# GpSimd's low halves moved behind the graph's softmax, weight maxima taken one period earlier, older batches' projections moved behind the last head scores

### Which function is being tuned?

```python
def _L0_gnn_ref(feature, graph, weight, wq, wk):
    output = feature @ weight
    alpha = einsum('bno,bmo->bnm', feature @ wq, feature @ wk)
    alpha = maximum(alpha, 0.0) * (graph != 0)
    alpha = softmax(alpha, axis=1)
    return einsum('bnm,bmo->bno', alpha, output)

def _L0_ffn_ref(token_inputs, Wg, Wq, Wk, Wv, Wo):        # 16 heads of 32
    gate = sigmoid((token_inputs @ Wg)[..., 0])
    _, idx = top_k(gate, N // 2)
    attn_in = take_along_axis(token_inputs, idx[..., None], axis=1)
    ...                                                   # q, k, v by heads
    attn = softmax(scores / sqrt(dh), axis=-1)
    o = einsum('bhqk,bkhd->bqhd', attn, v).reshape(B, C, D) @ Wo
    out = zeros_like(token_inputs)
    return out.at[arange(B)[:, None], idx].set(o * gate_sel[..., None])

x = x + _L0_gnn_ref(_layernorm(x), adj, weight, wq, wk)
x = x + _L0_ffn_ref(_layernorm(x), Wg, Wq, Wk, Wv, Wo)
```

### What does the change do?

GpSimd's list is put in another order: the low halves of o_s and of the first group of e_s go behind alpha_lo and behind xn_s's low halves; the other three groups of e_s go behind the second normalisation (xn2_ready). ScalarE's high halves and the SP queue's transposes are put in an order that goes with it. In the first four periods each weight's maximum is taken one period earlier, and some of the weights' low halves change their engine. In the last two periods the projections of older batches go behind the head scores, and a third buffer `picked` is added. The work computed stays the same.

```diff
@@ SP queue, period
-                if late:
-                    turn_o(h)
-                if turned:
-                    turn_e(f, 0)
-                    turn_e(f, 1)
                 if nxt:
                     turn_x(0, t, (t + 1) % 2, xn_hi_ready)
                     turn_x(1, t, (t + 1) % 2, xn_lo_ready)
+                if late and t < BATCHES:
+                    turn_o(h)
+                if turned:
+                    turn_e(f, 0)
...
                 if turned:
-                    turn_e(f, 2)
-                    turn_e(f, 3)
+                    for i in range(1, GROUPS):
+                        turn_e(f, i)
+                if t >= BATCHES:
+                    turn_o(h)
@@ GpSimd, period
-                if late:
-                    pool.wait_ge(o_hi_ready, h + 1)
-                    pool.tensor_tensor(o_s[1][:, :], o_norm[:, :, :].rearrange("p h d -> p (h d)"), o_s[0][:, :],
-                                       ALU.subtract).then_inc(o_lo_ready, 1)
-                if tail and not final(t):
-                    e_low(f, 0)
-                    if gnn:
-                        pool.wait_ge(alpha_lo_ready, g * TC + TC)
-                    for i in range(1, GROUPS):
-                        e_low(f, i)
+                if gnn and not first(t):
+                    pool.wait_ge(alpha_lo_ready, g * TC + TC)
                 if nxt:
-                    if not first(t):
-                        pool.wait_ge(alpha_lo_ready, g * TC + TC)
...
                     for c in range(TC):
                         pool.wait_ge(xn_hi_ready, g * TC + c + 1)
                         pool.tensor_tensor(xn_s[1][:, c, :], xn[:, c, :], xn_s[0][:, c, :], ALU.subtract)\
                             .then_inc(xn_lo_ready, 1)
...
+                if late and gnn:
+                    output_low()
+                if tail and gnn:
+                    e_low(f, 0)
                 if gnn:
                     inverse_std(1, g, moments2_ready, var2_ready, rstd2_ready)
...
+                if tail and gnn:
+                    pool.wait_ge(xn2_ready, g * TC + TC)
+                    for i in range(1, GROUPS):
+                        e_low(f, i)
@@ ScalarE, period
+                if nxt and not first(t) and not second(t):
+                    xn_high(0)
                 if gnn:
                     high(y[0][:, 1, :], ps_y[1][:, :], y_psum, g * TC + 2, y_hi_ready)
...
-                if tail and not final(t):
-                    e_high(f, 2)
-                    e_high(f, 3)
                 if nxt and not first(t):
-                    xn_high()
+                    xn_high(1)
+                if tail and gnn:
+                    for i in range(1, GROUPS):
+                        e_high(f, i)
@@ VectorE, period (the maxima of weights 3 to 6, here 4 and 5 of them)
                 if second(t):
-                    weight_maximum(4)
-                    weight_tops(3)
                     weight_scales(3)
...
+                if second(t):
+                    weight_maximum(5)
+                    weight_low(4)
...
+                if first(t):
+                    weight_scales(2)
+                    weight_maximum(4)
@@ TensorE, period
-                if draining(t):
-                    pe.wait_ge(o_sum_ready, h * 2 + 2)
-                    pe.wait_ge(o_t_loaded, h * 16 + 16)
-                    project(ps_proj).then_inc(proj_psum, 1)
...
-                if draining(t):
-                    pe.wait_ge(gated_ready, h + 1)
-                    attention_output(f)
                 if attn:
                     head_scores()
                 if draining(t):
+                    pe.wait_ge(o_sum_ready, h * 2 + 2)
+                    attention_output(f)
+                    pe.wait_ge(o_t_loaded, h * 16 + 16)
+                    project(ps_proj_drain).then_inc(proj_psum, 1)
                     values(buf_a)
                 if final(t):
                     transpose_exponentials(0)
                     transpose_exponentials(1)
-                    pe.wait_ge(o_t_loaded, h * 16 + 16)
-                    project(ps_proj_drain).then_inc(proj_psum, 1)
...
                     attend_group(3).then_inc(o_psum, 2)
+                    pe.wait_ge(gated_ready, h)
+                    pe.wait_ge(o_t_loaded, h * 16 + 16)
+                    project(ps_proj_drain).then_inc(proj_psum, 1)
```

More of the change, by code:

```diff
@@ L109, in gnn_then_routed_attention @@
         gate_out = [sb(f"gate_out{i}", [P, 1]) for i in range(2)]
-        picked = [sb(f"picked{i}", [P, 2]) for i in range(2)]
+        picked = [sb(f"picked{i}", [P, 2]) for i in range(3)]
         picked_z = [p[:, 0:1] for p in picked]
@@ L312, in third, with fourth @@
             return isinstance(t, int) and t == 2
+        def fourth(t):
+            return isinstance(t, int) and t == 3
         def draining(t):
@@ L380, in turn_picked, with load_picked @@
                     .then_inc(sel_t_loaded[b % 2], 16)
-            def load_picked(b):
-                if b > 1:
+            def load_picked(b, buf):
+                if b > 1 and buf == b % 2:
                     sp.wait_ge(gated_added[b % 2], b // 2 * 16)
-                sp.dma_start(picked[b % 2][:, :], route[b % 2][0:PICKED, DIM:ROW])\
+                sp.dma_start(picked[buf][:, :], route[b % 2][0:PICKED, DIM:ROW])\
                     .then_inc(picked_loaded[b % 2], 16)
@@ L391, in period @@
                     turn_picked(t - 1)
+                if t == BATCHES:
+                    load_picked(t - 1, 2)
                 if gnn and t + 2 < BATCHES:
@@ L394, in period @@
                     load_adj(t + 2, t % 2)
-                if late:
+                if nxt:
+                    turn_x(0, t, (t + 1) % 2, xn_hi_ready)
+                    turn_x(1, t, (t + 1) % 2, xn_lo_ready)
+                if late and t < BATCHES:
                     turn_o(h)
@@ L398, in period @@
                     turn_e(f, 0)
-                    turn_e(f, 1)
-                if nxt:
-                    turn_x(0, t, (t + 1) % 2, xn_hi_ready)
-                    turn_x(1, t, (t + 1) % 2, xn_lo_ready)
                 if gnn:
@@ L407, in period @@
                         load_x(t + 2, t % 2)
-                if 0 <= f < BATCHES:
-                    load_picked(f)
+                if 0 <= f < BATCHES - 2:
+                    load_picked(f, f % 2)
                 if turned:
-                    turn_e(f, 2)
-                    turn_e(f, 3)
+                    for i in range(1, GROUPS):
+                        turn_e(f, i)
+                if t >= BATCHES:
+                    turn_o(h)
+                if t == BATCHES:
+                    load_picked(f, f % 2)
             for t in range(BATCHES + 2):
@@ L466, in period, with outputs_normalised @@
                     inverse_std(0, g + 1, moments1_ready, var1_ready, rstd1_ready)
-                if late:
+                if second(t):
+                    weight_low(3)
+                def outputs_normalised():
                     for i in range(2):
@@ L473, in period, with output_low @@
                             ALU.mult).then_inc(o_norm_ready, 1)
+                def output_low():
+                    pool.wait_ge(o_hi_ready, h + 1)
+                    pool.tensor_tensor(o_s[1][:, :], o_norm[:, :, :].rearrange("p h d -> p (h d)"), o_s[0][:, :],
+                                       ALU.subtract).then_inc(o_lo_ready, 1)
+                if late:
+                    outputs_normalised()
+                if draining(t):
+                    for i in range(GROUPS):
+                        e_low(f, i)
+                if late and not gnn:
+                    output_low()
                 if past:
@@ L481, in period @@
                         pool.wait_ge(picked_row_ready, p * 2)
-                    pool.tensor_tensor(picked_row[buf][:, :], picked_id[buf], first_row[:, :], ALU.add)\
+                    id_buf = 2 if isinstance(p, int) and p == BATCHES - 1 else buf
+                    pool.tensor_tensor(picked_row[buf][:, :], picked_id[id_buf], first_row[:, :], ALU.add)\
                         .then_inc(picked_row_ready, 1)
@@ L509, in period @@
                             .then_inc(xn_lo_ready, 1)
-                if first(t):
-                    pool.wait_ge(alpha_lo_ready, TC)
-                    weight_low(3)
+                if late and gnn:
+                    output_low()
+                if tail and gnn:
+                    e_low(f, 0)
                 if gnn:
                     inverse_std(1, g, moments2_ready, var2_ready, rstd2_ready)
+                if second(t):
+                    pool.wait_ge(xn2_ready, g * TC + TC)
+                    weight_low(5)
+                if tail and gnn:
+                    pool.wait_ge(xn2_ready, g * TC + TC)
+                    for i in range(1, GROUPS):
+                        e_low(f, i)
+                if gnn:
                     if tail:
@@ L548, in scale_weight, with scaled_weight_high @@
```

(158 more changed lines are left out.)

3 lines of the change are left out of this document (removed).

### Where does the old version spend its time?

How to read it: one execution, slowest core, us unless ns; L and a number is a source line. 1 busy time by engine, 2 the same in 40 slices (tenths; PEclk the granted TensorE clock), 3 DMA queues, 4 the chain that set the end, 5 groups by cost and what they waited for, 6 DMA issues and landing times.

```text
span 1074.9 us, 26720 instructions
## 1 busy us (share of the span) xinstructions
PE 954.6 (89%) x10006; PEld 657.0 (61%) x10006; DVE 843.9 (79%) x1930; ACT 589.5 (55%) x1771; POOL 484.7 (45%) x617
## 2 busy tenths in 40 slices
PE   8768899999999999999999999999999999999754
PEld 4445676666667666666666666666666666666432
DVE  7768788888887888888878888888788888886722
ACT  2335565566665555666655556666555566655541
POOL 1333244555444454554444545544445455444431
PEclk9989899999999999999999999999999999999986
DMA  8323366756664666556646665566566655665542
GB/s 312 100 78 90 99 149 148 138 132 118 143 147 120 153 146 137 126 119 143 147 122 153 146 137 122 122 143 147 122 155 145 138 121 123 142 140 104 107 69 30
DMA packets 307370, 140.68 MB, mean 131 GB/s; under 512 B 270848, under 2 KB 279040, under 8 KB 307328
## 3 DMA queue, kind: packets, MB, share of 16 engines
q1 hardware_dynamic: 297024, 113.84, 47.4%
q0 software_dynamic: 9728, 25.24, 10.3%
q10 hardware_dynamic: 576, 1.05, 0.3%
HBM read 32.80 MB, written 42.01 MB: 70 GB/s over the span
## 4 chain that ended last, share of the span: by engine, by line
PE 67%; DVE 21%; issue 5%; ACT 4%; POOL 1%; POOLq 0%; DMA 0%; DVEq 0%; ACTq 0%; SPq 0%
PE bank L1030 60%; DVE al_bias L922 8%; ACT al_exp L655 3%; PE bank L1165 2%; DVE al_relu L919 2%; DVE alpha_lo L712 2%; DVE al_masked L913 2%; DVE y_lo L710 2%; PE bank L1133 2%; DVE alpha_hi L937 2%; PE bank L1057 1%; PE bank L1135 1%; PE bank L1126 1%; DVE w_max L720 1%; DVE al_rec L934 0%
## 5 line engine op out<-in xcount | busy, mean ns | idle before, releaser
L577 ACT ACTIVATE e<-bank,s_bias,unscale 128x128 f32<-128x128 f32 x512 | 228.5, 488 | 40.1 <-DVE s_bias L837 40.1
L460 POOL TENSOR_TENSOR e_s<-e,e_s 128x512 f16<-128x512 f32 x124 | 156.7, 1288 | 97.6 <-DVE alpha_lo L712 94.2
L1030 PE MATMUL bank<-sel_t,w_hi 128*128 128x128 f16 x2048 | 157.3, 220 | 0.3 <-DVE w_bound L746 0.3
L1030 PEld LDWEIGHTS bank<-sel_t,w_hi 128*128 128x128 f16 x2048 | 127.3, 98 | 7.4 <-DVE w_bound L746 0.3
L577 ACT ACTIVATION_READ_ACCUMULATOR e<-bank,s_bias,unscale 128x1 f32 x512 | 120.4, 235 | 0.0
L536 ACT ACTIVATE q_t_hi<-bank 128x512 f16<-128x512 f32 x32 | 19.1, 597 | 157.1 <-PE bank L1030 157.1
L520 POOL TENSOR_TENSOR rank_row<-rank_int,route_base 128x2 int32<-128x2 int32 x32 | 6.3, 197 | 208.6 <-DVE routed_row L710 181.6
L1030 PE MATMUL bank<-sel_t,w_lo 128*128 128x128 f16 x1024 | 99.7, 220 | 0.0
L1030 PE MATMUL bank<-y_hi,alpha_hi 128*128 128x512 f16 x128 | 41.2, 406 | 63.3 <-DVE y_lo L710 63.2
L833 DVE TENSOR_REDUCE s_max<-bank 128x4 f32<-128x512 f32 x128 | 87.5, 683 | 0.0
L1030 PE MATMUL bank<-w_hi,o_t 128*128 128x512 f16 x256 | 69.4, 396 | 19.7 <-DMA o_t<-o_s 19.0
(11 more groups left out here) (146 smaller groups left out, 2342.3 us busy)
## 6 DMA issues: line engine op xcount, KB each, us to landing
x_in<-in_x SPq DMA_DIRECT2D x32, 512.0 KB, 4.8
out<-x_mid SPq DMA_DIRECT2D x32, 512.0 KB, 3.3
adj_in<-in_adj_t SPq DMA_DIRECT2D x32, 256.0 KB, 2.7
e_t<-e_s SPq DMA_TRANSPOSE x124
w_raw<-in_gnn_wk_t ACTq DMA_DIRECT2D x4, 256.0 KB, 5.4
w_raw<-in_gnn_wq_t SPq DMA_DIRECT2D x4, 256.0 KB, 4.7
w_raw<-in_gnn_w SPq DMA_DIRECT2D x1, 1024.0 KB, 10.8
w_raw<-in_wq SPq DMA_DIRECT2D x1, 1024.0 KB, 11.5
```

What stands on the lines that cost most here:

```text
L460: pool.tensor_tensor(e_s[1][:, i, :], e[:, i, :, :].rearrange("p k n -> p (k n)"), e_s[0][:, i, :], ALU.subtract).then_inc(e_lo_ready, 1)
L577: last = act.activation(e[:, i, j, :], ps_scores[i][:, j * P:j * P + P], ACT.Exp, bias=s_bias[:, h:h + 1], scale=unscale_scores, accum_out ...
L1030: last = pe.matmul(dst, lhs(l, k), rhs(r, k), start=(n == 0 and k == 0), stop=(n == 2 and k == steps - 1))
```

### How fast was the old version?

| | us |
|---|---|
| median of 3 runs | 1078.64 |
| the profiled execution's own time | 1076.67 |
| its span in the profile | 1074.9 |
| TensorE busy (matmuls) | 954.6 (89%) |
| VectorE busy | 843.9 (79%) |
| ScalarE busy | 589.5 (55%) |
| GpSimd busy | 484.7 (45%) |

### What did the forecast say?

The prediction took TensorE to bound the steady period once its wait for y_lo was gone. From 1078.6 us it subtracted 57 (steady periods), 8 (start) and 12 (end), giving about 1002 us, range 986 to 1022.

### Did it help?

The kernel now needs 8.3% less time.

| | before | after |
|---|---|---|
| median, us | 1078.35 (1076.07 to 1081.17, 4 runs) | 989.2 (988.49 to 989.77, 4 runs) |
| ratio to before | | 0.917, 95% interval 0.9154 to 0.9186 |
| span in the profile, us | 1074.9 | 986.7 |
| TensorE busy, us | 954.6 (89%) | 940.2 (95%) |
| GpSimd busy, us | 484.7 (45%) | 509.1 (52%) |

The kernel became 89 us faster, at the low end of the predicted 986 to 1022 us.

The account below looks back on a forecast made before the run.

Parts of the forecast that it names:

- main term: Steady periods: with both GpSimd subtractions behind alpha_lo, al_bias falls to about 0.25 us; removed y_lo waits return 57 us.
- TensorE would become the limit of the period: Steady periods: the chain to y_lo shortens by 2.7 us, more than TensorE's 2.1 us idle, so TensorE limits.
- the moved work would fit: GpSimd behind alpha_lo: four to five operations of 1.1 to 1.7 us fit before second normalisation and projection, about 1 us spare.
- The steady gain: TensorE's waits for y_lo ahead of the graph's messages, 63.2 us in 30 periods: 57 us of them returned.
- The two smaller terms: Start and end of the kernel: about 8 us from weight maxima, 12 us from waits for the transposed o_t.
- The first periods: Start: weight maxima taken a period ahead, against low halves newly on VectorE, return about 8 of 12.0 us waits.
- The drain: End: projections moved behind the 19.0 us of waits for the transposed o_t return 12 us.
- The feared way to a slower end: Bunched low halves delay o_t, second normalisation or head scores 2.7 us in 30 periods: 81 us back, near 1083; slower 0.04.

### Why was the prediction right in its main term, and where its sizes were off?

**The main cause.** In each steady period VectorE's al_bias, an operation on 128x2 elements, was held until GpSimd had finished two subtractions, 2.97 us at the median in place of 0.23, and TensorE waited at the messages for y_lo, which follows from it. The change moves both subtractions behind alpha_lo. Putting only these two back into the changed kernel took 1058.65 us in place of 989.2, and putting back one of them 1023.22. Moving GpSimd's subtractions (with the order of the transposes) in the old kernel, and nothing else, took 1010.71 us in place of 1077.56: 67 of the 89 us, with the steady periods as fast as in the changed kernel. al_bias took 0.23, 1.91 and 3.02 us with none, one and two subtractions beside it, and ended with the last of them.

**That TensorE would become the limit of the period** was right: 732.53 us busy in 733.04 us of 26 periods.

**That the moved work would fit, with about 1 us to spare,** was right: GpSimd waits 1.31 us for the moments of the second normalisation after its bunch is done. It fits only because three of e_s's four groups go behind that normalisation: with them ahead of it the kernel took 1005.11 us.

**The steady gain, forecast at 57 us, was 69.0 us.** This is the term that was mis-sized, in two ways. Its 12 us are nearly the whole distance from the forecast of 1002 us to the measured 989.2, which lies 3 us inside the range. The two smaller terms missed in opposite directions, by 2.3 and 1.6 us, and that they nearly cancel is luck.

First, each idle stretch cost more than the 2.1 us that the list of waits shows. Of the 63.2 us that the forecast started from, 58.2 us in 27 waits stood in the steady periods, the rest in the first periods and the drain. Two rows of the old kernel's timeline (start, us, operation, idle before it):

```profile
535.03 1.03 PE L1030 MATMUL bank<-w_hi,sel_t 128*128 128x512 f16 x4
538.20 1.01 PE L1030 MATMUL bank<-y_hi,alpha_hi 128*128 128x512 f16 x2 [2.14 <-DVE y_lo L710]
```

The last four matmuls before the wait span 1.03 us and each is shown with 0.38 us, so they start every (1.03 - 0.38) / 3 = 0.22 us, and the next could have started at 535.03 + 4 x 0.22 = 535.9 us. It started at 538.20: 2.3 us were lost, not 2.14, since the modelled end of the last matmul covers the rest. That is 62 us in 27 periods, 4 us more than the list gives.

Second, TensorE's granted clock fell behind four of these idle stretches, in the 10 us from 322.16, 532.16, 752.16 and 962.16 us, and nowhere in the steady periods after the change. One of them by windows of the kernel before (the last three columns are granted clock, DMA share, GB/s):

```profile
536.00:537.00 1.00, 0.06 (x1) 0.00 (x0) 0.96 (x4) 1.00 (x3) 0.00 (x0) 1.00 1.33 252
537.00:538.00 1.00, 0.00 (x0) 0.00 (x0) 1.00 (x3) 1.00 (x3) 0.34 (x1) 1.00 0.68 142
538.00:539.00 1.00, 0.80 (x2) 0.28 (x3) 0.96 (x3) 0.94 (x2) 1.00 (x2) 0.57 0.00 0
539.00:540.00 1.00, 1.00 (x4) 0.43 (x3) 0.42 (x1) 0.00 (x0) 1.00 (x2) 0.50 0.00 0
```

After two idle microseconds the messages run at 0.50 of full speed, which is the lower level of 1.2 GHz. The period from 960.20 us, which has such a fall in it, takes 32.10 us where the one ahead of it took 30.46: 1.64 us. If the other three falls cost as much (an estimate), the four come to 6.6 us, and what is left of 69.0 is 62.4 us or 2.31 us in each of 27 periods, as the starts of the matmuls say. With both subtractions put back into the changed kernel, and waits of up to 2.3 us again, the clock fell behind three of the 27 stretches (0.84, 0.83 and 0.83 in the 10 us from 157.00, 437.00 and 747.00).

**The first periods, where each weight's maximum is taken a period earlier, were forecast at 8 us and gave 5.7 us.** TensorE's wait for weight maxima went from 12.0 to 0.3 us as expected, but low halves in their new places meet: in the second period one on GpSimd runs beside one on VectorE, and the next on GpSimd runs beside VectorE's z_junk. From the timeline after:

```profile
57.75 4.06 POOL L460 TENSOR_TENSOR w_lo<-w_raw,w_hi 128x2048 f16<-128x2048 f32 x1
...
78.55 4.45 POOL L460 TENSOR_TENSOR w_lo<-w_raw,w_hi 128x2048 f16<-128x2048 f32 x1 [1.12 <-DVE xn L814]
```
```profile
58.49 5.47 DVE L749 SCALAR_TENSOR_TENSOR w_lo<-w_raw,w_scale,w_hi 128x2048 f16<-128x2048 f32 x1
...
79.00 4.55 DVE L1023 SCALAR_TENSOR_TENSOR z_junk<-xn,gate_row 128x512 f16<-128x512 f32 x1
```

VectorE's low half took 2.35 us each time before, and z_junk 0.69 us at most: 3.1 and 3.9 us lost, and both stand in the chain that ended last (start, us, what):

```profile
58.58 5.38 DVE w_lo L749
...
78.39 5.17 DVE z_junk L1023 x4
```

The same hold that the change removes from the steady periods it makes anew in the second period. Behind the first of these two holds TensorE waits 3.9 us for w_diag, behind the second 3.4 us for z_junk. It also waits 3.6 us for xqk_t_lo in that period, which was not followed up. That moving these weights' low halves would get the time back was not tried.

**The drain, where older projections go behind the head scores, was forecast at 12 us and gave 13.6 us** (82.6 to 69.0). The 19.0 us of waits for the turned o_t are gone; among those that stand there instead are 2.0 us for sel_t and 3.1 us for e_t. Before the change the first of these waits lasted 11.32 us, and the eight matmuls behind it ran slower (1.87 us for four where others take 1.03). With only the steady order changed, the drain stayed at 82.3 us. The new orders of the first periods and of the drain were not run by themselves; their sizes are read from the time of each stage before and after.

**The feared way to a slower end**, bunched low halves that make the second normalisation late, is real but small: 16 us where the prediction set 81, and only with all four groups of e_s ahead of the normalisation.

### What carries over to other kernels?

An operation on two columns that takes 3 us is held, not slow: compare its fastest instance with its median, and look at which GpSimd operation ends when it ends. GpSimd's subtractions belong beside VectorE operations that they do not hold, here those with an input in PSUM and the statistics of x_mid. A single tensor input from SBUF is no assurance, as al_bias has only one and a scalar, so each move should be checked for the VectorE operation that it will meet next. An idle stretch of TensorE is worth its row in the list of waits, plus the modelled tail of the last matmul, plus the chance that the clock falls behind it.

### What did the runs show of the hardware?

- al_bias was held across two back-to-back GpSimd operations, not let in between them: it took 1.91 us with one subtraction ahead and 3.02 us with two.
- z_junk was let in between: the second z_junk of the steady period after starts at 508.11 beside three e_s subtractions, of which the first ends at 509.21 and the second at 510.76, and it ends at 509.75. Why the two differ was not tested.
- The VectorE operations that were held read and write SBUF only: al_bias, the weights' low half (two inputs in SBUF) and z_junk (two inputs in SBUF). In the steady period after, the second z_junk takes 1.64 us beside three e_s subtractions, in place of 0.68. Those with one input in PSUM were not: y_lo took 0.69 us and v's low half 0.69 us beside xn_s_lo. Nor were the statistics of x_mid, with one input in SBUF: 0.69 us beside an e_s subtraction. The Trainium skill, SBUF — State Buffer, "Who interferes with whom", says so in the form of an exclusive lock on a pair of ports: a tensor_scalar can take it, a VectorE instruction with two SBUF inputs contends with a GpSimd instruction that reads SBUF, and one with at most one such input outside the two-port modes does not. By that rule, the trace agrees for all of these.
- GpSimd's indirect DMA did not hold al_bias: 0.23 us in the middle of one that lasts 1.63 us.
- Of the 27 idle stretches of about 2.3 us in the steady periods before, four were followed by half the clock; with both subtractions put back, three of 27. With one subtraction put back, and waits of 1.1 us, the clock stayed at 1.00 throughout the steady periods.
